# Routing stage of a decoder layer: the issue of the experts' weight loads moves from SyncE to ScalarE

### What does this kernel compute?

```python
x = x + _L0_xattn_ref(_layernorm(x), ctx_1024, ctx_1024, ...)   # sa @ Wo.T + bo ends the attention
# _L0_ffn_ref, on the rows xt = layernorm(x)
logits = xt @ gate_w.T
scores = softmax(logits)
idx = top_k(scores + gate_b, 2)
h1 = einsum('td,efd->etf', xt, w1) + b1      # w1, w3: 8 x 512 x 256
h3 = einsum('td,efd->etf', xt, w3) + b3
y = einsum('etf,edf->etd', swiglu(h1 * h3), w2) + b2     # w2: 8 x 256 x 256
shared = swiglu((xt @ sw1.T + sb1) * (xt @ sw3.T + sb3)) @ sw2.T + sb2
```

### What was edited?

The function that issues an expert's three loads moves from the SyncE program to the ScalarE program. There it is called once at the beginning, and then in each batch behind the copies of that batch's expert and ahead of the copies of o. Its wait for the turned weights is dropped, since ScalarE has waited for each turned group before copying it. SyncE keeps the loads of rows and the store of zeros.

```diff
             @block.sync
...
-                def load_weights(e):
-                    if e > 0:
-                        sp.wait_ge(w_turned, e * G)
-                    for n, name in enumerate(("w1", "w3")):
-                        src = w[name][e] if e < NE else w["s" + name]
-                        sp.dma_start(raw13[:, n], src.rearrange("(c p) d -> p c d", p=P)).then_inc(raw_in, 16)
-                    src = w["w2"][e] if e < NE else w["sw2"]
-                    sp.dma_start(raw2[:], src.rearrange("(c p) f -> p c f", p=P)).then_inc(raw_in, 16)
-
                 load_rows(0)
                 load_rows(1)
-                load_weights(0)
                 sp.wait_ge(zeros_done, 1)
...
                 for b in range(B):
                     if b + 2 < B:
                         load_rows(b + 2)
-                    load_weights(b + 1)
                 sp.wait_ge(zeros_out, 16)
...
             @block.scalar
...
+                def load_weights(e):
+                    for n, name in enumerate(("w1", "w3")):
+                        src = w[name][e] if e < NE else w["s" + name]
+                        act.dma_start(raw13[:, n], src.rearrange("(c p) d -> p c d", p=P)).then_inc(raw_in, 16)
+                    src = w["w2"][e] if e < NE else w["sw2"]
+                    act.dma_start(raw2[:], src.rearrange("(c p) f -> p c f", p=P)).then_inc(raw_in, 16)
+
...
+                load_weights(0)
                 keep_o(0)
...
                     keep_weights(b, range(NXP, G))
+                    load_weights(b + 1)
                     if b + 2 < B:
                         keep_o(b + 2)
                 keep_weights(NE, range(G))
```

### Where does the old version spend its time?

One profiled execution on the slowest core, in us unless ns is written; L12 is line 12 of the kernel. 1 busy time (PEld: TensorE's weight loads), 2 busy tenths in 40 slices (PEclk: granted clock), 3 DMA queues, 4 the chain that ended last, 5 costly groups with the idle time before them and its releaser, 6 DMA issues. The chain is left out here.

```text
span 1941.7 us, 39504 instructions
## 1 busy us (share of the span) xinstructions
PE 1686.3 (87%) x10124; PEld 1020.5 (53%) x10125; DVE 1362.5 (70%) x3897; ACT 1032.3 (53%) x2065; POOL 541.6 (28%) x700
## 2 busy tenths in 40 slices
PE   5883899999889959999999999687396999999896
PEld 3551455555456636556555656476153555555543
DVE  3774777777447759889998999443552878887745
ACT  1332566666545559999999999343221222222221
POOL 0113122222235302213321330254274211211076
PEclk9995899999989979999999999898597999999999
DMA  4997455555377642443434243477121111111174
GB/s 133 265 286 205 86 111 109 103 99 106 42 235 239 219 133 56 97 99 66 99 99 99 65 100 78 126 255 234 45 72 56 51 58 54 54 57 56 41 242 148
DMA packets 361341, 231.79 MB, mean 119 GB/s; under 512 B 220260, under 2 KB 335340, under 8 KB 361196
## 3 DMA queue, kind: packets, MB, share of 16 engines
q1 hardware_dynamic: 339892, 162.22, 32.3%
q0 software_dynamic: 21376, 68.70, 12.2%
HBM read 150.69 MB, written 79.76 MB: 119 GB/s over the span
## 5 line engine op out<-in xcount | busy, mean ns | idle before, releaser
L703 DVE CUSTOM_DVE_ANT_0 xa_neg<-xa_sc,kx_bias 128x512 f32<-128x512 f32 x512 | 337.5, 687 | 59.9 <-PE xa_sc L658 50.3
L750 ACT ACTIVATE xa_prob<-xa_neg,xa_nmax 128x512 f32<-128x512 f32 x512 | 352.3, 722 | 25.1 <-DVE xa_nmax L703 22.5
L668 PE MATMUL xa_ptp<-k_ident,xa_prob 128*128 128x128 f32 x2048 | 313.5, 275 | 2.8 <-ACT xa_prob L750 1.7
L1027 DVE CUSTOM_DVE_ANT_0 sa_neg<-sa_sc,kf_causal 128x128 f32<-128x128 f32 (+3 forms) x512 | 232.3, 489 | 85.1 <-PE sa_sc L949 75.9
L668 PEld LDWEIGHTS xa_ptp<-k_ident,xa_prob 128*128 128x128 f32 x2048 | 250.6, 142 | 64.9 <-issue 20.2
L2065 PE MATMUL ex_hp<-xk_w,ex_xgT 128*128 x576 | 261.3, 597 | 0.0
L1062 ACT ACTIVATE sa_pT<-sa_ring 128x512 f32<-128x512 f32 (+3 forms) x512 | 201.1, 444 | 103.0 <-PE sa_ring L988 94.3
L658 PE MATMUL xa_sc<-xa_ks,xa_qs 96*128 96x512 bf16 x512 | 198.0, 387 | 26.5 <-DMA xa_ks<-scratch_parts 26.4
L736 ACT COPY xa_pT<-xa_ptp 128x512 f32<-128x512 f32 x320 | 183.2, 573 | 0.0
L949 PE MATMUL sa_sc<-sa_ks,sa_qs 96*128 96x128 bf16 (+3 forms) x512 | 154.5, 314 | 19.8 <-DMA sa_ks<-scratch_parts 18.1
L2065 PEld LDWEIGHTS ex_hp<-xk_w,ex_xgT 128*128 128x128 f32 x576 | 104.8, 192 | 104.6 <-issue 104.6
(11 more groups left out here) (244 smaller groups left out, 2907.4 us busy)
## 6 DMA issues: line engine op xcount, KB each, us to landing
scratch_qkv<-ps_qkv SPq DMA_DIRECT2D x32, 384.0 KB, 3.1
scratch_parts<-ps_parts POOLq DMA_DIRECT2D x32, 384.0 KB, 3.8
scratch_parts<-pc_parts POOLq DMA_DIRECT2D x32, 384.0 KB, 2.7
scratch_ys<-ex_ysb SPq DMA_DIRECT2D x72, 128.0 KB, 1.7
ps_src<-scratch_qkv SPq DMA_DIRECT2D x64, 128.0 KB, 4.3
kx_mask<-in_mask_Bx1xSxS_ik_dram SPq DMA_DIRECT2D x8, 1024.0 KB
rt_raw<-in_L_ffn_w_dram SPq DMA_DIRECT2D x16, 512.0 KB
sa_qs<-scratch_parts SPq DMA_DIRECT2D x32, 192.0 KB, 2.9
```

Source lines behind the costliest of these rows:

```text
L668: last = nc.tensor.transpose(ptp[:, i % NPT, kt * P:(kt + 1) * P], prob[:, i % NP_, kt * P:(kt + 1) * P], k["ident"][:])
L703: nc.vector.tensor_tensor_reduce(out=neg[:, j % NA], in0=sc[:, bank_of(j)], in1=bias[:, t], scale=-1.0, scalar=HUGE, op0=ALU.add, op1=ALU. ...
L750: nc.scalar.activation(prob[:, j % NP_], neg[:, j % NA], ACT.Exp, bias=nmax[:, j % NM:j % NM + 1], scale=-1.0).then_inc(prob_done, 1)
L1027: nc.vector.tensor_tensor_reduce(out=neg[:, j % NSC, 0:W], in0=sc[:, j % NSC, 0:W], in1=k["causal"][:, t, 0:W], scale=-1.0, scalar=HUGE, o ...
```

### How fast was the old version?

| | |
|---|---|
| median of 3 runs | 1951.55 us (1947.88 to 1952.68) |
| profiled execution | 1943.34 us, span 1941.7 us |
| TensorE busy | 1686.3 us (87%) |
| VectorE busy | 1362.5 us (70%) |
| ScalarE busy | 1032.3 us (53%) |
| GpSimd busy | 541.6 us (28%) |
| routing stage | first load issued at 1242.6 us, last weight copy begun at 1362.7 us |

### What did the forecast say?

The prediction took TensorE's in-order list to bound the routing stage; +6.6 us late sums, -2.5 absorbed waits, +1.4 last loads and +1 start gave about +6.5, rounded to +6: 1957.5 us, range 1949 to 1966.

### What happened to the run time?

The kernel now needs 0.93% more time.

The changed kernel took 1971.08 us (median of 5 runs, 1966.79 to 1974.31) against 1952.68 us for the kernel before, run beside it (1947.88 to 1955.95): a ratio of 1.0093, 95% interval 1.0070 to 1.0115. It is slower by about 18 us, three times what was forecast.

The account below looks back on a forecast made before the run.

Parts of the forecast that it names:

- What bounds the stage: Routing stage: TensorE's in-order list binds it; a step without a wait for data takes about 10.6 us.
- ScalarE's issues delay the sums: Three issues per expert ahead of ScalarE's copy of o start TensorE's sums 1.1 us later, six times: +6.6 us.
- the weights are asked for 0.7 us later: Weights requested at the end of ScalarE's copies instead of TensorE's turns, 0.7 us later.
- The longer steps absorb 2.5 us of the waits for weights: Experts' steps with rows to sum: longer steps partly absorb 3.5 us of raw-weight waits, -2.5 us.
- the end adds 1.4: The last two weight loads have nothing to hide behind and land later: +1.4 us.
- Earlier rows gain nothing: Rows come earlier, but TensorE waits for them only at the start, so no gain.
- The start, +1 us: At the start weights 0 compete with the first rows of o: +1 us.
- The way to the other side: Cheap ScalarE issues, early rows clear DMA engines, half of 14 us weight waits goes: 1945 us; over 0.3% faster 0.1.

### Why was the prediction wrong?

The main cause of the loss is that the experts' weights are longer in flight, in a loop over one raw buffer that had no slack: the rows leave earlier, GpSimd's stores with them, and both move beside the weights. From the request for expert 1 to the landing of expert 7 the changed kernel takes 20.5 us longer, 13.7 us of it in flight (62.4 against 48.7 us for seven experts). Rows that leave one batch earlier, tried alone in the kernel before, cost 0.57% (0.28 to 0.86), with 8.8 us more of waits for weights and no more work for TensorE. With a second raw buffer and the rest of the change left as it was, the kernel took 1950.0 us beside 1948.0 us before, a ratio of 1.0007 (0.9989 to 1.0025): the loss was gone. That last run doesn't price the flight alone, since a second buffer also takes away the 8.1 us that the kernel before waited for the experts' weights, and it was not tried there.

The second cause is ScalarE's time in the issues, which makes its copies of o late. Copies of o held back by extra ScalarE work, tried alone in the kernel before (each sum waited 1.92 us for them instead of 1.16 us), cost 0.37% (0.12 to 0.62). The two add up to 0.94%, and the change cost 0.93%; with intervals this wide that can be luck, and these two runs alone don't settle which cause is the larger. What puts the flight first is the changed kernel itself: with its copies of o no longer late it still took 1971.8 us, with the flight out of the loop 1950.0 us. TensorE's lower clock came with both causes.

Step by step:

- **What bounds the stage: half right.** The forecast had TensorE's in-order list at 10.6 us a step as the only limit. The weights' loop was a second one of the same length: where TensorE showed no wait before, the weights had landed 0.29, 0.04, 0.09 and 0.16 us ahead of their turn (at 1289.41, 1300.44, 1311.00 and 1333.08 us). Where TensorE does wait, 0.04 us also pass between landing and turn (1279.05 and 1279.09 us), so 0.04 us is no slack at all. A wait of zero was read as slack.

- **ScalarE's issues delay the sums, 1.1 us six times, 6.6 us: right in mechanism and near in size.** Waits for the copies of o in the six steps rose from 7.0 to 12.2 us, 5.3 us. But in the changed kernel this term was covered by the weights: with the issues moved behind the copies of o these waits went back to 7.0 us, those for raw weights rose from 13.5 to 23.7 us, and the kernel took 1971.8 us, no better. That the weights are asked for 0.7 us later was wrong: their first issue left 0.05 us behind the last turn (1274.93 against 1274.88 us), before 0.03 us (1304.65 against 1304.62 us).

- **The longer steps absorb 2.5 us of the waits for weights, and the end adds 1.4: wrong, in sign for the first.** In experts 1 to 6 the waits rose from 3.5 to 4.5 us though each step was longer, and for expert 7 from 4.6 to 9.0 us. Only the shared expert, alone on the DMA engines, kept its 5.9 us.

- **Earlier rows gain nothing, since TensorE doesn't wait for them: this step failed.** It asked who waits for the rows on TensorE's path and not what they start. Two things had kept the DMA engines clear for the weights: SyncE's one order, with the rows issued behind them, and GpSimd, which waited 30.2 us for rows of x and so stored the normed rows 5 us or more behind the weights of experts 2 to 6. The change took both away. GpSimd's wait fell to 9.5 us, its store left 0.3 us behind the weights' first issue (1289.83 against 1289.54 us), the load of o 0.9 us. In that flight the three queues moved, by the DMA view of 1289.54 to 1298.76 us in the kernel after (queue: packets, MB, share of 16 engines):

```profile
q10 hardware_dynamic: 1328, 1.31, 47.2%
q0 software_dynamic: 244, 0.87, 25.3%
q1 hardware_dynamic: 660, 0.66, 22.8%
```

  In the flight of 1293.93 to 1300.44 us before, GpSimd's queue had moved almost nothing, and the rows only what is above 1.31 MB in q1:

```profile
q1 hardware_dynamic: 1676, 1.67, 85.7%
q0 software_dynamic: 47, 0.13, 5.2%
```

  The Trainium skill says on its page "DMA: Bandwidth & Descriptors", section "Issuing engines are not separate DMA queues", that DMAs started by different engines run on the same 16 DMA engines and interleave, and that starting them on several saves only the sequencers' time. This case's traces agree: 5.8 us alone from either queue, 10.4 us beside 1.57 MB.

- **The clock was left out.** In the stretch from expert 0's first turn to expert 7's, seven steps, the granted clock was 1.00 in each of the first six before and 0.59 to 0.88 in four of them after, and TensorE was busy 73.7 us instead of 63.1 us. The late copies of o are not the only thing behind that. The third step, at 0.59, has 5.8 of these 10.6 us and came behind a wait of 1.90 us for weights; with the issues moved behind the copies of o, two steps ran at 0.73 and 0.59, behind waits for weights of 4.92 and 4.67 us. Mending the slow sums alone won nothing: with short filler turns in the waits for o every sum was back from up to 5.4 us to 3.7 us, the waits for weights rose from 13.5 to 16.7 us, two steps still ran at 0.69 and 0.89, and the kernel stayed at 1971.3 us. But it has a price: with the rows held back until the expert before had been copied, the weights flew longer (65.5 against 62.4 us), TensorE was busy only 66.3 us, and the kernel was 0.66% (0.49 to 0.83) above the kernel before instead of 0.93% (0.70 to 1.15). How much of the 18 us is the clock's is open.

- **The start, +1 us: about right.** From the first load of rows to expert 0's first turn it took 23.4 us, before 22.8 us.

- **The way to the other side** was that early rows leave the DMA engines to the weights. The opposite happened, by the same traffic.

So the direction held, and the size missed by a factor of three, because a second loop of equal length was taken for slack and the traffic beside it for free. The 6 us of the forecast are about what late copies of o cost alone (0.37%, some 7 us).

### What carries over to other kernels?

Before a load moves to another queue, list what its old queue ordered it against: one issuing engine also gives precedence, and transfers that it kept behind the critical one will run beside it. A buffer that is loaded, used and loaded again is a loop; compare its landings with the moment of use, since "no wait" can mean no slack either, and give it a second buffer before tuning who issues. Two loops of equal length hide each other: moving ScalarE's issues behind the copy of o was worth nothing with one raw buffer and 18.3 us of 87.4 us with two.

### What did the runs show of the hardware?

A weight load's time in flight grew with what else moved: with one raw buffer and for the same 1.31 MB, 5.7 to 5.8 us with nothing beside it, 6.1 to 6.4 us beside 0.25 to 0.29 MB, 7.7 to 8.4 us beside 0.78 to 0.92 MB, 9.2 to 9.4 us beside 1.50 to 1.53 MB, 10.1 to 10.4 us beside 1.57 MB, 10.6 to 12.2 us beside some 2.1 MB. The amount is not all of it: beside about 0.5 MB the flights lay between 6.2 and 9.0 us, beside about 1.1 MB between 8.7 and 11.0 us. What makes these differ was not tried.

ScalarE's issues took 0.37 to 1.06 us each, and the first began while the weight copy ahead of it in the program was only starting (1274.93 against 1274.96 us); the next copy began only after the third issue.

TensorE's granted clock fell from 1.00 to 0.50 at gaps that look alike, and eight turns that took 1.04 us took 1.92 us in the changed kernel's third step. The Trainium skill's page "TensorE: Matmul & The Clock Gate" (section "What's actually happening") names two levels, 2.4 and 1.2 GHz; a factor of 1.85 is near that. With two buffers a single gap of 2.1 to 3.0 us in a step was followed by slow sums in each of six steps; with early rows alone, gaps of 1.2 us and 1.4 to 2.4 us in each step left it at 1.00 in all six; and of the changed kernel's three gaps of 1.94 to 2.04 us ahead of the sums, one was followed by slow sums (5.41 us) and two were not (3.72 us); behind the first of these two came the wait of 1.90 us for weights and then the third step at 0.59. What decides between them was not tried.
